# Attention's sixteen steps as eight batches of two on TensorE

## The chip, the cores and the metric

One Trainium2 chip; the kernel runs on all 8 of its cores, each on one of the 8 elements of the batch, with no traffic between cores. The time is the device time of the slowest core in microseconds. Before the change it is 63.24 us, the median of 3 runs (62.87 to 63.65).

## The reference

One transformer block on x (8, 256, 128), in float32:

```python
x = x + attn(layernorm(x), w_qkv, w_out)   # 16 heads of 64, causal, softmax(q k^T / 8)
x = x + ffn(layernorm(x), ...)
# ffn: h = layer_norm(x, ln1_g, ln1_b); h = h @ ternary(w1).T + b1; h = gelu(h) (exact)
#      h = layer_norm(h, ln2_g, ln2_b); out = h @ ternary(w2).T + b2      (hidden size 512)
# ternary(w): s = mean(|w|); round(w / s) clipped to -1..1, times s
```

## The kernel before, in words

A core holds its 256 rows of x as two tiles of 128. Heads go in pairs: 8 pairs of two heads of 64 fill the 128 partitions. Attention is 16 **steps** s: steps 0 to 7 are the pairs with the second tile of queries (256 keys), steps 8 to 15 the same pairs with the first tile (128 keys, as the mask is causal). All queues are written out by hand, each engine runs its own in order, and semaphores join them. What a step does:

- TensorE `scores(s)` (L710 to L723): two heads side by side in the array, 64 rows each; for steps 0 to 7 three products of rounded parts (hi x hi, lo x hi, hi x lo), for steps 8 to 15 one product of `qk_whole`, which GpSimd has joined (`join_qk`, L293). Both heads' scores go to banks 0 and 1 (in odd steps from 9 on to 4 and 6), so the scores of a step wait until the earlier ones are masked.
- VectorE `mask_and_max(s)` (L467): adds the mask and takes the negated maximum, one instruction for each head. ScalarE `exponential(s, h)` (L375): the exponential of each head with its sum. VectorE `invert(s)` (L477): the reciprocals. GpSimd `normalise(s)` (L286): the product with them, for both heads.
- TensorE `transpose_probs(s)` (L725), ScalarE `probsT_copy(s)` (L381), TensorE `weigh_values(s)` (L743; the heads side by side by columns, 64 each), VectorE `out_copy(s)` (L497), TensorE `project_out(s)` (L768), summed over the pairs in one bank for each tile.

Up to step 5 each step also projects q and k of a later pair (`project_qk`, `qk_high` on ScalarE, `qk_low` on VectorE), and up to step 2 a quarter of the values (`project_v`, `v_copy`). Before them stands the split of the weights into high and low parts (`w_high`, `q_low`, `k_low`, `v_high`, `v_low`).

The order is staggered: TensorE in slot i gives out scores(i), projections, project_out(i-4), weigh_values(i-3), transpose_probs(i-2). VectorE in slot i masks step i, then inverts step i-1, subtracts for a later pair, copies the value product of step i-3, and then does a share of the feed-forward work. That share is the sum of |w| (`weight_sum`), the scales, the rounding to ternary weights in three passes for each matrix (`ternary_round`, `_clip`, `_end`; L531 to L543), the sums for the second norm (`add_shift`), and the statistics of the first tile's second norm (`ln2`, `ln2_end`, `norm_h`), which step 7's projection releases. The power of that norm, `ln2_power(0)` (L313), stands on GpSimd behind the normalisation of step 12. The sequences of TensorE and VectorE after the 16 slots (L870 to L887 and L649 to L669) finish the last steps, then the feed-forward matmuls: up, gelu on ScalarE, the Gram matrix of the gelus for the norm's variance, down, and the output.

## Time and profile before

| | before |
|---|---|
| median of 3 runs | 63.24 us |
| the profiled execution | 62.38 us, its span 60.5 us (the slowest core; the others 59.7 to 60.3) |
| TensorE busy, share of the span | 87% in matmuls, 68% in weight loads |
| VectorE, ScalarE, GpSimd busy | 71%, 61%, 50% |
| chain that ended last, by engine | TensorE 46%, VectorE 22%, DMA 15%, ScalarE 2% |
| granted TensorE clock | full in every slice |

The span is from the first to the last instruction of the core; the time of the execution lies 1.9 us above it. In the profile PE is TensorE, PEld its weight loads, DVE VectorE, ACT ScalarE, POOL GpSimd, SP the queue of the transfers. Matmuls are pipelined: the duration of one is longer than the distance to the next, so a rate is read from starts. The same holds, by less, for the other engines. A line that begins with L is the line of the kernel.

### The profile page before, as it was taken

To read this page: it belongs to the slowest core of one execution; us is meant where nothing else is said; L and a number is where in the kernel's file an instruction comes from. 1 tells how busy PE (TensorE), PEld (TensorE's weight loads), DVE (VectorE), ACT (ScalarE), POOL (GpSimd) and SP (SyncE) were. 2 spreads that over 40 slices of the span, in tenths; PEclk is the share of its full clock that TensorE was granted. 3 is DMA by queue.
4 is the path that set the end of the run, shared out by engine and by line. 5 is a ranking of instruction groups with operands and counts; after the bars stand their busy time and mean duration, and the time that the engine had idled before them with its cause. 6 is when DMAs were issued, how large, how long until landed. Compare 5 with 4: busy or idle time off the path is not lost.

```text
span 60.5 us, 1253 instructions; the slowest of 8 cores (59.7 to 60.5 us)
## 1 busy us (share of the span) xinstructions
PE 52.6 (87%) x408; PEld 41.0 (68%) x408; DVE 42.7 (71%) x166; ACT 36.6 (61%) x117; POOL 30.4 (50%) x46
## 2 busy tenths in 40 slices
PE   0999978997789999999998997699999999699900
PEld 0999865666477869697775764466666768589900
DVE  0056448279997989559899999998577877563620
ACT  4302084499787797676875490987677966516100
POOL 5925014089988594738292477487465400303030
PEclk9999999999999999999999999999999999999999
DMA  0599999830000000000000000000000000000101
GB/s 0 141 140 226 319 344 268 276 144 11 0 0 0 0 16 0 5 0 0 0 0 0 11 0 0 0 0 0 0 0 0 0 11 0 0 0 0 41 2 43
DMA packets 1429, 3.02 MB, mean 50 GB/s; under 512 B 144, under 2 KB 912, under 8 KB 1424
## 3 DMA queue, kind: packets, MB, share of 16 engines
q1 hardware_dynamic: 1424, 2.96, 17.3%
q8 instruction: 3, 0.05, 0.3%
q14 instruction: 2, 0.02, 0.1%
HBM read 2.83 MB, written 0.13 MB: 49 GB/s over the span
## 4 chain that ended last, share of the span: by engine, by line
PE 46%; DVE 22%; DMA 15%; issue 5%; ACT 2%; SPq 2%; POOLq 1%; POOL 1%; DVEq 0%
DMA w_sb<-w_qkv 15%; PE bank L754 10%; PE bank L722 8%; PE bank L740 8%; PE bank L775 7%; DVE probs L472 5%; DVE tern L543 4%; DVE clipped L538 3%; PE bank L694 3%; DVE w_lo L436 3%; DVE rounded L533 2%; PE bank L802 2%; PE bank L695 2%; PE bank L696 2%; PE bank L810 2%
## 5 line engine op out<-in xcount | busy, mean ns | idle before, releaser
L290 POOL TENSOR_TENSOR probs<-probs,inv_total 128x512 f32<-128x512 f32 (+1 forms) x15 | 12.7, 845 | 11.4 <-DVE inv_total L479 11.4
L378 ACT ACTIVATE probs<-probs,neg_max 128x256 f32<-128x256 f32 (+1 forms) x32 | 14.6, 457 | 3.5 <-DVE neg_max L472 3.4
L472 DVE CUSTOM_DVE_ANT_0 probs<-bank,mask 128x256 f32<-128x256 f32 (+1 forms) x32 | 10.1, 350 | 1.6 <-PE bank L722 1.5
L386 ACT COPY probsT<-bank 128x256 f32<-128x256 f32 x24 | 8.0, 371 | 4.0 <-PE bank L740 3.9
L754 PE MATMUL bank<-probsT,v_sb 128*64 128x128 f32 x96 | 8.6, 288 | 0.0
L740 PE MATMUL bank<-ident,probs 128*128 128x128 f32 x48 | 8.4, 287 | 0.0
L775 PE MATMUL bank<-wo_sb,outT 128*128 128x128 f32 x32 | 7.0, 307 | 1.0 <-DVE outT L499 1.0
L824 PE MATMUL bank<-ident 128*128 128x128 f32 x32 | 6.2, 369 | 1.4 <-POOL ident L258 1.4
L824 PEld LDWEIGHTS bank<-ident 128*128 128x128 f32 x32 | 5.9, 281 | 1.4 <-POOL ident L258 1.4
L740 PEld LDWEIGHTS bank<-ident,probs 128*128 128x128 f32 x48 | 5.2, 142 | 2.2 <-issue 1.9
L463 DVE TENSOR_TENSOR qk_lo<-bank,qk_hi 128x512 fp32r<-128x512 f32 x7 | 4.8, 686 | 2.6 <-ACT qk_hi L366 2.5
L775 PEld LDWEIGHTS bank<-wo_sb,outT 128*128 128x128 f32 x32 | 4.8, 189 | 2.5 <-DVE outT L499 1.4
L296 POOL TENSOR_TENSOR qk_whole<-qk_hi,qk_lo 128x256 f32<-128x256 f32 x8 | 6.4, 811 | 0.0
L754 PEld LDWEIGHTS bank<-probsT,v_sb 128*64 128x64 f32 x96 | 4.9, 135 | 1.9 <-issue 0.2
L378 ACT ACTIVATION_READ_ACCUMULATOR probs<-probs,neg_max 128x1 f32 x32 | 6.1, 192 | 0.0
L499 DVE COPY outT<-bank 128x128 f32<-128x128 f32 x16 | 4.5, 284 | 2.2 <-PE bank L754 2.2
L351 ACT ACTIVATE w_hi<-w_sb 128x128 fp32r<-128x128 f32 (+2 forms) x6 | 2.6, 482 | 5.2 <-DMA w_sb<-w_qkv 5.2
L694 PE MATMUL bank<-xT_hi,w_hi 128*128 128x256 f32 x14 | 4.8, 342 | 0.6 <-DVE w_lo L436 0.4
L366 ACT CAST qk_hi<-bank 128x512 fp32r<-128x512 f32 x7 | 4.1, 583 | 1.5 <-PE bank L696 1.4
L275 POOL TENSOR_TENSOR w_lo<-w_sb,w_hi 128x128 fp32r<-128x128 f32 (+2 forms) x3 | 2.7, 912 | 3.6 <-ACT w_hi L351 3.5
L722 PE MATMUL bank<-qk_whole 64*128 64x128 f32 x32 | 3.9, 322 | 0.2 <-issue 0.2
L722 PE MATMUL bank<-qk_hi 64*128 64x256 f32 x16 | 3.1, 379 | 1.1 <-DVE neg_max L472 1.1
(102 smaller groups left out, 103.6 us busy)
## 6 DMA issues: line engine op xcount, KB each, us to landing
w_sb<-w_qkv SPq DMA_DIRECT2D x1, 768.0 KB, 9.1
w_sb<-w_qkv SPq DMA_DIRECT2D x1, 576.0 KB, 6.0
wo_sb<-w_out SPq DMA_DIRECT2D x1, 512.0 KB, 10.3
wf_sb<-w_ffn SPq DMA_DIRECT2D x1, 512.0 KB, 11.1
w_sb<-w_qkv SPq DMA_DIRECT2D x1, 192.0 KB, 3.1
x_sb<-x SPq DMA_DIRECT2D x1, 128.0 KB, 2.4
out<-y SPq DMA_DIRECT2D x2, 64.0 KB, 1.7
col_sb<-columns SPq DMA_DIRECT2D x1, 71.0 KB, 10.4
```

The lines of the kernel that those rows point to most:

```text
L290: nc.gpsimd.tensor_tensor(p_, p_, inv_total[:, s].unsqueeze(2).to_broadcast([P, 2, keys(s)]), ALU.mult).then_inc(probs_ready, 1)
L296: nc.gpsimd.tensor_tensor(qk_whole[:, p], qk_hi[:, p, :, 0:P].bitcast(F32), qk_lo[:, p, :, 0:P].bitcast(F32), ALU.add).then_inc(qk_joined, 1)
L378: nc.scalar.activation(p_, p_, ACT.Exp, bias=neg_max[:, s, h:h + 1], scale=-1.0, accum_out=total[:, s, h:h + 1]).then_inc(exp_done, 1)
L386: nc.scalar.copy(probsT[:, s, cols], ps_T[s][:, cols]).then_inc(probsT_ready, 1)
L463: nc.vector.tensor_tensor(qk_lo[:, p].rearrange("p c s -> p (c s)"), ps_qk(p), qk_hi[:, p].rearrange("p c s -> p (c s)").bitcast(F32), ALU ...
L472: nc.vector.tensor_tensor_reduce(out=probs[:, s, h, 0:k], in0=ps_score[s][h][:, 0:k], in1=mask[:, 2 * P - k:], scale=1.0, scalar=MASKED, o ...
L694: nc.tensor.matmul(ps, w_hi[:, p, c], xT_hi[:], start=True, stop=False)
L722: last = nc.tensor.matmul(ps_score[s][h][:, 0:k], a[d], c[d], start=n == 0, stop=n == len(terms) - 1)
L740: last = nc.tensor.transpose(ps_T[s][:, o:o + P], probs[:, s, h, kt * P:(kt + 1) * P], ident[:])
L754: last = nc.tensor.matmul(ps_out[s][d], v_sb[:, kt, p, d], probsT[:, s, (2 * kt + h) * P:(2 * kt + h + 1) * P], start=kt == 0, stop=kt == ...
L775: nc.tensor.matmul(ps_x1[f], outT[:, s], wo_sb[:, p], start=False, stop=p == PAIRS - 1).then_inc(x1_made, 1)
L824: nc.tensor.matmul(bank[1][:, 0:P], ident[:], ident[:], start=True, stop=True)
```

## The change

TensorE, VectorE and ScalarE go through the steps in 8 batches i of steps 2i and 2i+1. Scores of both steps lie side by side in the banks (columns by the parity of the step), and one semaphore step tells of both. On TensorE a batch gives out scores of both steps, projections of two pairs (batches 0 to 2), in batch 0 all the remaining value projections, then project_out of batch i-3, transposes of batch i-1, value products of batch i-2. On VectorE a batch masks both steps, subtracts for two pairs, inverts the sums of both steps and then copies the value products of batch i-2 in one instruction; the feed-forward shares are spread over the batches by new numbers. On ScalarE the exponentials of the first step, two casts, the exponentials of the second, then the transposed probabilities of batch i-1 (one copy for two steps with 128 keys). GpSimd keeps its order, but w2_gains, add_chunks are asked for one step later. The diff, cut to its core:

```diff
-        ps_score = [(bank[4], bank[6]) if s > PAIRS and s % 2 else (bank[0], bank[1]) for s in range(STEPS)]
-        ps_T = [bank[2 + s % 2] if s < PAIRS else bank[{STEPS - 2: 0, STEPS - 1: 1}.get(s, 2)] for s in range(STEPS)]
+        def score_columns(s):
+            pair = (bank[4], bank[6]) if s // 2 in (5, 7) else (bank[0], bank[1])
+            return [b[:, (s % 2) * keys(s):(s % 2 + 1) * keys(s)] for b in pair]
+        ps_score = [score_columns(s) for s in range(STEPS)]
+        ps_T = [bank[2 + s % 2] if s < PAIRS else bank[2][:, (s % 2) * S:(s % 2 + 1) * S] if s < STEPS - 2
+                else bank[s - STEPS + 2] for s in range(STEPS)]
...
                     join_qk(s + JOIN_AHEAD)
-                if s == PAIRS - 1:
+                if s == PAIRS:
                     w2_gains()
-                if s == PAIRS + 1:
+                if s == PAIRS + 2:
                     add_chunks()
-                if s == FFN_SLOT:
+                if s == STEPS - 4:
...
-                    cols = slice(2 * kt * P, 2 * (kt + 1) * P)
-                    nc.scalar.copy(probsT[:, s, cols], ps_T[s][:, cols]).then_inc(probsT_ready, 1)
+            def probsT_copy(i):
+                for s in steps_of(i):
+                    if i < HALF:
+                        act.wait_ge(probsT_made, s + 1)
+                        for kt in range(QT):
+                            cols = slice(2 * kt * P, 2 * (kt + 1) * P)
+                            nc.scalar.copy(probsT[:, s, cols], ps_T[s][:, cols]).then_inc(probsT_ready, 1)
+                    elif i == BATCHES - 1:
+                        act.wait_ge(probsT_made, s + 1)
+                        nc.scalar.copy(probsT[:, s, 0:S], ps_T[s][:, 0:S]).then_inc(probsT_ready, 1)
+                if HALF <= i < BATCHES - 1:
+                    act.wait_ge(probsT_made, 2 * i + 2)
+                    nc.scalar.copy(probsT[:, 2 * i:2 * i + 2, 0:S],
+                                   bank[2][:].rearrange("p (n k) -> p n k", n=2)).then_inc(probsT_ready, 1)
...
-            for i in range(STEPS):
-                if i + QK_AHEAD < PAIRS:
-                    qk_high(i + QK_AHEAD)
-                exponential(i, 0)
-                if T_LAG <= i < STEPS - 1:
-                    probsT_copy(i - T_LAG)
-                exponential(i, 1)
-                if i == STEPS - 1:
-                    probsT_copy(i - T_LAG)
-                if i < QT:
-                    v_copy(i)
-            for s in range(STEPS - T_LAG, STEPS):
-                probsT_copy(s)
+            for i in range(BATCHES):
+                a, z = steps_of(i)
+                if i == 0:
+                    v_copy(0)
+                for h in range(2):
+                    exponential(a, h)
+                if z + 2 < PAIRS:
+                    qk_high(a + 2)
+                    qk_high(z + 2)
+                for h in range(2):
+                    exponential(z, h)
+                if i == 0:
+                    v_copy(1)
+                else:
+                    probsT_copy(i - 1)
+            probsT_copy(BATCHES - 1)
...
+            def out_copy(i):
+                dve.wait_ge(out_made, i + 1)
+                nc.vector.tensor_copy(outT[:, 2 * i:2 * i + 2],
+                                      bank[5][:, 0:2 * P].rearrange("p (n q) -> p n q", n=2)).then_inc(outT_ready, 1)
+            def end_out_copy(s):
+                dve.wait_ge(out_made, out_copies(s + 1))
                 nc.vector.tensor_copy(outT[:, s], ps_out[s]).then_inc(outT_ready, 1)
...
             qk_low(0)
             qk_low(1)
             dve.wait_ge(consts, 2)
-            for i in range(STEPS):
-                mask_and_max(i)
+            for i in range(BATCHES):
+                a, z = steps_of(i)
+                mask_and_max(a)
+                mask_and_max(z)
                 if i == 0:
                     q_low(2)
-                else:
-                    invert(i - 1)
-                if i in ABS_SLOTS:
-                    weight_sum(ABS_SLOTS.index(i))
-                if i + QK_AHEAD < PAIRS:
-                    qk_low(i + QK_AHEAD)
-                if 1 <= i <= QT:
-                    v_copy(i + 1)
-                if i == SCALE_SLOT:
+                if z + 2 < PAIRS:
+                    qk_low(a + 2)
+                    qk_low(z + 2)
+                if i < BATCHES - 1:
+                    invert(a)
+                if i == 0:
+                    v_copy(2)
+                    v_copy(3)
+                if i < BATCHES - 1:
+                    invert(z)
+                if i >= 2:
+                    out_copy(i - 2)
+                if i == 1:
+                    weight_sum(0)
+                    weight_sum(1)
+                if i == 2:
                     weight_means()
-                if i >= PV_LAG:
-                    out_copy(i - PV_LAG)
-                if i == SCALE_SLOT:
                     weight_scales()
-                if i == PAIRS - 2:
                     ternary_round(1)
+                if i == 3:
                     ternary_clip(1)
-                if i == PAIRS - 1:
                     ternary_end(1)
+                if i == 4:
                     ternary_round(0)
-                if i == PAIRS:
+                    add_shift(0)
+                if i == 5:
                     ternary_clip(0)
+                    add_shift(1)
+                if i == 6:
                     ternary_end(0)
-                if i in SHIFT_SLOTS:
-                    add_shift(SHIFT_SLOTS.index(i))
-                if i == FFN_SLOT - 1:
                     ln2(0)
-                if i == FFN_SLOT:
                     ln2_end(0)
-                if i == FFN_SLOT + 2:
+                    add_shift(2)
+                    add_shift(3)
+                if i == BATCHES - 1:
                     norm_h(0)
+            invert(STEPS - 2)
             end_normalise(STEPS - 1)
+            out_copy(BATCHES - 2)
             affine_h(0)
             sum_bias()
-            for s in range(STEPS - PV_LAG, STEPS):
-                out_copy(s)
+            for s in steps_of(BATCHES - 1):
...
-            def scores(s):
-                p, k = s % PAIRS, keys(s)
-                pe.wait_ge(qk_ready, p + 2)
-                if s >= 1:
-                    pe.wait_ge(scores_masked, 2 * s if s <= PAIRS else 2 * s - 2)
-                if s < PAIRS:
-                    rows = slice(tile_of(s) * P, (tile_of(s) + 1) * P)
-                    terms = [(a[:, p, 0, rows], c[:, p, 1]) for a, c in ((qk_hi, qk_hi), (qk_hi, qk_lo), (qk_lo, qk_hi))]
-                else:
...
@@ -833,32 +872,39 @@
             keep_warm(WARM[2])
             project_qk(1)
             project_v(0)
-            for i in range(STEPS):
+            for i in range(BATCHES):
                 scores(i)
-                if i + QK_AHEAD < PAIRS:
-                    project_qk(i + QK_AHEAD)
-                if i < 2 * QT - 1:
-                    project_v(i + 1)
-                if i >= X1_LAG:
-                    project_out(i - X1_LAG)
-                if i >= PV_LAG:
-                    weigh_values(i - PV_LAG)
-                if i == SCALE_SLOT:
+                if i < HALF - 1:
+                    project_qk(2 * i + 2)
+                    project_qk(2 * i + 3)
+                if i == 0:
+                    for j in range(1, 2 * QT):
+                        project_v(j)
+                if i == 2:
                     weight_totals()
-                if i >= T_LAG:
-                    transpose_probs(i - T_LAG)
-                if i == FFN_SLOT + 3:
-                    transpose_h(0)
-                    w2_sums()
-            project_out(STEPS - 4)
+                if i >= 3:
+                    for s in steps_of(i - 3):
+                        project_out(s)
+                if i >= 1:
+                    for s in steps_of(i - 1):
+                        transpose_probs(s)
+                if i >= 2:
+                    for s in steps_of(i - 2):
+                        weigh_values(s)
+            transpose_h(0)
+            w2_sums()
+            for s in steps_of(BATCHES - 3):
+                project_out(s)
             transpose_probs(STEPS - 2)
+            for s in steps_of(BATCHES - 2):
+                weigh_values(s)
             transpose_probs(STEPS - 1)
-            weigh_values(STEPS - 3)
             up(0, (0,))
             weigh_values(STEPS - 2)
+            for s in steps_of(BATCHES - 2):
+                project_out(s)
             weigh_values(STEPS - 1)
```

## Rows read from the trace of the kernel before

**Rows 1.** Busy time of each engine by stretch: us, busy (instructions), clock, DMA, GB/s.

```profile
35.00:40.00 5.00, 4.01 (x38) 2.71 (x38) 4.96 (x18) 3.17 (x15) 3.24 (x4) 1.00 0.00 0
40.00:45.00 5.00, 5.00 (x42) 3.26 (x40) 3.89 (x24) 3.82 (x16) 3.30 (x7) 1.00 0.00 0
```

**Rows 2.** TensorE in order of time, early step: start, us, engine, line, operation, shapes.

```profile
22.30 0.28 PE L722 MATMUL bank<-qk_lo,qk_hi 64*128 64x256 f32 x2
22.42 0.28 PE L722 MATMUL bank<-qk_hi,qk_lo 64*128 64x256 f32 x2
22.63 0.39 PE L694 MATMUL bank<-xT_hi,w_hi 128*128 128x256 f32 x1
```

**Rows 3.** TensorE in order of time, one late step.

```profile
43.15 0.49 PE L722 MATMUL bank<-qk_whole 64*128 64x128 f32 x4
43.57 0.49 PE L775 MATMUL bank<-wo_sb,outT 128*128 128x128 f32 x2
43.98 0.44 PE L754 MATMUL bank<-probsT,v_sb 128*64 128x128 f32 x4
44.35 0.44 PE L740 MATMUL bank<-ident,probs 128*128 128x128 f32 x2
44.72 0.49 PE L722 MATMUL bank<-qk_whole 64*128 64x128 f32 x4
```

**Rows 4.** VectorE's groups by form: count, busy us, mean ns, idle before and releaser.

```profile
L463 DVE TENSOR_TENSOR qk_lo<-bank,qk_hi 128x512 fp32r<-128x512 f32 x7 | 4.8, 686 | 2.6 <-ACT qk_hi L366 2.5
L499 DVE COPY outT<-bank 128x128 f32<-128x128 f32 x16 | 4.5, 284 | 2.2 <-PE bank L754 2.2
...
L436 DVE SCALAR_TENSOR_TENSOR w_lo<-w_sb,w_hi 128x512 fp32r<-128x512 f32 x1 | 1.6, 1627 | 0.0
...
L511 DVE TENSOR_REDUCE abs_sum<-wf_sb 128x1 f32<-128x512 f32 x2 | 1.3, 663 | 0.0
```

**Rows 5.** ScalarE's groups by form.

```profile
L378 ACT ACTIVATE probs<-probs,neg_max 128x256 f32<-128x256 f32 x16 | 8.2, 513 | 1.0 <-DVE neg_max L472 1.0
...
L378 ACT ACTIVATE probs<-probs,neg_max 128x128 f32<-128x128 f32 x16 | 6.4, 402 | 2.5 <-DVE neg_max L472 2.5
L378 ACT ACTIVATION_READ_ACCUMULATOR probs<-probs,neg_max 128x1 f32 x32 | 6.1, 192 | 0.0
L366 ACT CAST qk_hi<-bank 128x512 fp32r<-128x512 f32 x7 | 4.1, 583 | 1.5 <-PE bank L696 1.4
```

**Rows 6.** VectorE in order of time, the first step's masks.

```profile
12.51 0.69 DVE L463 TENSOR_TENSOR qk_lo<-bank,qk_hi 128x512 fp32r<-128x512 f32 x1 [1.52 <-ACT qk_hi L366]
13.12 0.41 DVE L472 CUSTOM_DVE_ANT_0 probs<-bank,mask 128x256 f32<-128x256 f32 x1
...
13.46 0.42 DVE L472 CUSTOM_DVE_ANT_0 probs<-bank,mask 128x256 f32<-128x256 f32 x1
```

**Rows 7.** VectorE's ternary work and GpSimd beside it, in order of time.

```profile
34.11 0.47 DVE L533 TENSOR_SCALAR rounded<-wf_sb,scale 128x512 f32<-128x512 f32 x1
...
35.19 1.29 DVE L538 TENSOR_SCALAR clipped<-rounded 128x512 f32<-128x512 f32 x1
...
35.16 1.04 POOL L290 TENSOR_TENSOR probs<-probs,inv_total 128x512 f32<-128x512 f32 x1 [1.25 <-DVE inv_total L479]
36.15 1.22 POOL L303 TENSOR_TENSOR w_gain<-tern,gc 128x512 f32<-128x512 f32 x1
```

**Rows 8.** VectorE in order of time, step 14's first mask.

```profile
45.26 0.29 DVE L472 CUSTOM_DVE_ANT_0 probs<-bank,mask 128x128 f32<-128x128 f32 x1 [0.15 <-PE bank L722]
45.48 0.08 DVE L472 DVE_READ_ACCUMULATOR2_ANT neg_max<- 128x1 f32 x1
45.48 0.28 DVE L472 CUSTOM_DVE_ANT_0 probs<-bank,mask 128x128 f32<-128x128 f32 x1
```

**Rows 9.** GpSimd in order of time, from step 12's normalisation to the power.

```profile
44.35 0.61 POOL L290 TENSOR_TENSOR probs<-probs,inv_total 128x256 f32<-128x256 f32 x1 [1.19 <-DVE inv_total L479]
44.92 0.60 POOL L316 TENSOR_TENSOR r<-var,neg_half 128x1 f32<-128x1 f32 x1
```

**Rows 10.** ScalarE in order of time, the first tile's gelus.

```profile
52.10 1.14 ACT L392 ACTIVATE gT<-bank,col_sb 128x128 f32<-128x128 f32 x4 [1.18 <-PE bank L802]
```

More of the change, by code:

```diff
@@ L40, in build_block @@
     STEPS = QT * PAIRS
+    BATCHES = STEPS // 2
     HALF = PAIRS // 2
@@ L50, in keys, with steps_of, probsT_copies, out_copies @@
         return P * (tile_of(s) + 1)
-    def key_tiles(steps):
-        return sum(keys(s) for s in range(steps)) // P
+    def steps_of(i):
+        return 2 * i, 2 * i + 1
+    def probsT_copies(steps):
+        return 2 * min(steps, PAIRS) + max(0, min(steps, STEPS - 2) - PAIRS) // 2 + max(0, steps - STEPS + 2)
+    def out_copies(steps):
+        return min(steps, STEPS - 2) // 2 + max(0, steps - STEPS + 2)
     x_tiles = x.rearrange("(q p) e -> p q e", p=P)
@@ L141, in build_block @@
         ps_v = [bank[n] for n in (3, 5, 7, 3)]
-        ps_out = [bank[{STEPS - 2: 6, STEPS - 1: 4}.get(s, 5)][:, 0:P] for s in range(STEPS)]
+        ps_out = [bank[{STEPS - 2: 6, STEPS - 1: 4}.get(s, 5)][:, (s % 2) * P:(s % 2 + 1) * P] for s in range(STEPS)]
         ps_x1 = [bank[7][:, 0:P], bank[3][:, 0:P]]
@@ L148, in build_block @@
         ps_down = [bank[6][:, 0:E], bank[7][:, 0:E]]
-        ps_abs = bank[5][:, P:P + 2]
+        ps_abs = bank[7][:, P:P + 2]
         ps_w2 = bank[7][:, 2 * P:]
@@ L706, in project_v, with scores @@
                 nc.tensor.matmul(ps_v[j][:], xT_hi[:, rows], w_lo[:, pairs, 2], start=False, stop=True).then_inc(v_made, 1)
-            def scores(s):
-                p, k = s % PAIRS, keys(s)
-                pe.wait_ge(qk_ready, p + 2)
-                if s >= 1:
-                    pe.wait_ge(scores_masked, 2 * s if s <= PAIRS else 2 * s - 2)
-                if s < PAIRS:
-                    rows = slice(tile_of(s) * P, (tile_of(s) + 1) * P)
-                    terms = [(a[:, p, 0, rows], c[:, p, 1]) for a, c in ((qk_hi, qk_hi), (qk_hi, qk_lo), (qk_lo, qk_hi))]
-                else:
-                    pe.wait_ge(qk_joined, p + 1)
-                    terms = [(qk_whole[:, p, 0], qk_whole[:, p, 1])]
-                for n, (a, c) in enumerate(terms):
-                    for h in range(2):
-                        d = slice(h * D, (h + 1) * D)
-                        last = nc.tensor.matmul(ps_score[s][h][:, 0:k], a[d], c[d], start=n == 0, stop=n == len(terms) - 1)
+            def scores(i):
+                pe.wait_ge(qk_ready, min(2 * i + 3, PAIRS + 1))
+                if i > 0:
+                    pe.wait_ge(scores_masked, 4 * i if i <= HALF else 4 * (i - 1))
+                for s in steps_of(i):
+                    p, k = s % PAIRS, keys(s)
+                    if s < PAIRS:
+                        rows = slice(tile_of(s) * P, (tile_of(s) + 1) * P)
+                        terms = [(a[:, p, 0, rows], c[:, p, 1]) for a, c in ((qk_hi, qk_hi), (qk_hi, qk_lo), (qk_lo, qk_hi))]
+                    else:
+                        pe.wait_ge(qk_joined, p + 1)
+                        terms = [(qk_whole[:, p, 0], qk_whole[:, p, 1])]
+                    for n, (a, c) in enumerate(terms):
+                        for h in range(2):
+                            d = slice(h * D, (h + 1) * D)
+                            last = nc.tensor.matmul(ps_score[s][h], a[d], c[d], start=n == 0, stop=n == len(terms) - 1)
                 last.then_inc(scores_made, 1)
```

41 lines of the change are left out of this document (16 added, 25 removed).

## The prediction

> **What bounds the kernel now.** I read the chain of waits first, then the busy times by stretch, then each engine's order of time. Of the span the chain lies for 46% on TensorE and for 22% on VectorE (the table of the page). In 40 to 45 us TensorE has no gap and VectorE and ScalarE have some; in 35 to 40 VectorE is full [rows 1]. Inside TensorE's groups two matmuls follow each other in 0.12 us, but from the last scores to the first projection it is 0.21, and the first of a group costs extra again [rows 2]. A late step takes 1.57 us for four groups [rows 3]. In each group 0.22 us is streaming (four pieces at 0.11, or two pairs side by side), so about 0.17 of each 0.37 to 0.42 comes with the change of how the array is divided (64 by 128 for scores, whole for projections and transposes, 128 by 64 for values). That is what the change can save: four changes a step become three a batch, 0.17 x 5 = 0.85 us per two steps.
>
> **Why it is not all gained.** Up to batch 4 the scores share two banks, so scores of batch i+1 wait for both masks of batch i (later for those of batch i-1), and in every batch the masks wait for VectorE, which is in order. Before, VectorE inverted step s-1 only after masking s, when the exponentials were long done. Now both inversions of a batch stand in the same batch as its masks, ahead of the copy of the values and of all feed-forward work. So VectorE waits for four exponentials that begin after its first mask, and the next batch's masks are behind this.
>
> Prices: a mask 0.34 us from start to start early [rows 6] and 0.22 late [rows 8], and 0.1 more until ScalarE begins (0.08 of it the read of the minimum, [rows 8]); an exponential 0.50 early and 0.40 late, 0.19 for reading its accumulator [rows 5]; cast or subtraction of a projected pair 0.49 and 0.60 from start to start (busy 0.58 and 0.69) [rows 4, 5]. The copy of two value products is not in the trace: no less than the copy of one (0.28), no more than two of them; I take the 0.34 of a mask of the same 256 columns. GpSimd's normalisation 1.04 early, 0.61 late [rows 7, 9]. From an early batch's first mask to the end of its second inversion: 0.45 + 4 x 0.50 + 0.2 (the last accumulator read, and the inversion) = 2.65 us, plus 0.98 for the two casts while there are projections left; late 0.32 + 4 x 0.40 + 0.2 = 2.1.
>
> One more price matters. A VectorE operation from SBUF to SBUF alone took 0.47 us for 512 columns, the next one 1.29, and it ended 0.28 after GpSimd's normalisation did [rows 7]: it waits for GpSimd's running instruction, runs, and the next of GpSimd's waits in turn. The Trainium skill says so (SBUF — State Buffer, section "SBUF: two separate sides": the pair of ports shared by VectorE and GpSimd is an exclusive lock for the whole instruction); the trace agrees, and the rule speaks against this change, as each piece of ternary work now stands just behind two inversions that have set GpSimd going; by it the waits below add up to 2.5 us, without it to none (the first rival).
>
> **The batches**, each by the start of its first mask.
> - Batch 0. Scores now wait for the second pair's subtraction, 12.51 to 13.20 [rows 6], not the first's. 0.1 to start, twelve matmuls (five pitches 0.12 and 0.1 extra, 0.3 for the last): first mask at 14.3, against 13.12. Bounds of the loss: 0 to 1.4.
> - Then four masks 1.38, q_low of the last piece (0.69 as a plain subtraction of that size, 1.63 as measured beside GpSimd [rows 4]; I take 0.8, GpSimd being nearly done), two subtractions 1.2, two copies of the same size 1.2, inversions 0.15: batch 1 at 19.0.
> - Batch 1: 3.65 as above, two weight sums 1.25 [rows 4]: batch 2 at 23.9.
> - Batch 2: 3.65, copy 0.34, means and scales 0.6, the rounding, held by GpSimd until about 29.1: batch 3 at 29.4.
> - Batch 3: 2.7, copy 0.34, the clip waits for the normalisation of step 7 (33.35) and runs 0.28, the end 0.33: batch 4 at 34.0, where step 8's mask, behind the rounding of 34.11 [rows 7], began at 34.5.
> - Batch 4: 2.1, 0.34; the rounding waits for w2_gains (till 37.15, [rows 7] for its size), the shift for the normalisation of step 9: batch 5 at 38.15.
> - Batch 5: 2.45, then 1.15 for clip and shift beside the chunk sums: batch 6 at 41.75.
> - Batch 6: 2.45, ternary_end 0.3, ln2 and ln2_end 0.7, two shifts 0.5: step 14's mask at 45.75, against 45.26 [rows 8].
>
> So the loop comes out 0.5 us late: TensorE's saved changes become idle time in front of it. Its own sums are shorter throughout: batch 4 needs 0.44 for scores, 0.44 for projections, 0.88 for transposes 6 and 7, 0.88 for values 4 and 5 and three changes, 3.15 us; batches 5 and 6, as steps with half the keys come in, 2.7 and 2.3; where VectorE and ScalarE take 4.15, 3.6 and 4.0.
>
> **The end** loses more. ln2_power(0) stands on GpSimd after the normalisation of step 12 and ahead of that of 13, as before, but ln2_end(0) now comes behind ternary_end in batch 6. Variance at 45.25, power 0.60 [rows 9], normalisation 13 over at 46.5: TensorE waits from 45.15 to 46.55 for transpose 13. After it the two value products end at 47.5, VectorE copies them (47.85), only then norm_h(0) (48.3), and TensorE waits again at transpose_h(0). From there w2_sums 0.43, projections 10 and 11 0.44, transpose 14 0.22, values 12 and 13 0.6: 50.2. Their copy is ahead of affine_h on VectorE: 51.0, and TensorE, with transpose 15 done, waits. Then up, values 14, projections 12 and 13, values 15, up, projections 14 and 15 and the last two ups: ten pieces of 0.22 and four changes at 0.17, 53.9. The gelus began at 52.10 [rows 10]. Against before the batch leaves here six steps' work after the last masks where there were fewer; without the waits the same work would end at 52.6. The rest (gelu, Gram, down, output) is unchanged and shifts whole; nothing covers it.
>
> Sum: the last up at +1.8 us. Against the profiled execution: span 60.5 becomes 62.3, its time 62.38 becomes 64.2. The median of the runs is 0.86 above the profiled one; 63.24 + 1.8 = **65.0 us**.
>
> Edits at nothing: the fewer copies of probsT (they stand on ScalarE behind the exponentials, off VectorE's path); join_qk of GpSimd, which is ahead of need; the abs sums' bank; SP's queue, on which nothing moves. Without the idle time of GpSimd between inversions the joins would delay normalisations by their own length. What is moved ahead on TensorE (v projections, 2.1 us all in batch 0) lies in the wait for batch 1's subtractions, and queues nothing critical behind it.
>
> **Rivals.**
> - *The loop's waits are smaller* (0.31): VectorE finds the ports free, since an operation may come in ahead of GpSimd's. Of the 2.5 us of waiting that I counted in batches 2 to 5, all would go: step 14's first mask at 43.25, 2.0 ahead of before, and the end's 1.3 still lost: -0.7. Half of it gone: +0.55. Time 62.5 to 64.1. For it: the one operation at 0.47. Against: the other with 1.29 [rows 7].
> - *TensorE sets the pace of the late batches* (0.11, faster). The place is batches 4 to 6, the point is where VectorE's part of a batch gets below TensorE's 2.3 to 3.15. Then 8.15 instead of 11.75 us, step 14 masked at 42.1, 3.1 ahead of before; the end costs its 0.5 to 1.3: 61.0. Against: four exponentials and the mask alone are 2.1. For: TensorE is the only engine without a gap now [rows 1]. The Trainium skill (TensorEngine Tiling (Array Packing), "Key Properties": changing the tiling mode drains TensorE) would promise this gain; the pitches of [rows 2] agree that each change costs, and by that rule alone, at 0.17 x 5 for each of eight pairs, the time would be 56.4.
> - *Everything waits more* (0.10): q_low is again 1.63 (+0.8), and a normalisation that comes behind a join delays transposes 0.5 more in all: +3.1, 66.3.
> - That the order is not what the words say is excluded: the diff writes each queue out.
>
> **Numbers.** The forecast (0.48) has its own range 64.1 to 66.2. Two per cent, what a measurement of this kernel can tell from no change, is 1.26 us. Slower is the forecast and the third rival: 0.58; within 2% the first: 0.31; faster the second: 0.11. The range leaves out the faster tail and the far end of the slow one: 62.5 to 66.2.
>
> **What would show it.** First mask at 14.3; masks of steps 4, 8 and 14 at 23.9, 34.0 and 45.8; idle time of VectorE at the reciprocals of odd steps with ScalarE as releaser, near 1 us a batch late; TensorE idle before scores and before transpose 13 and the projections, its busy share well below the 87% of now; the ternary operations at 0.8 to 1.3 us. It is wrong if the late batches come every 3.2 us or less, or if ln2_power does not hold the normalisation of step 13.

## The result, and the profile after

The changed kernel takes 68.52 us (median of 6 runs, 67.63 to 69.94), the kernel before 63.05 (6 runs, 62.34 to 63.65): a ratio of 1.084 with an interval of 1.075 to 1.094. It is slower, as forecast, but by 5.5 us and not by 1.8, and 68.52 lies beyond the 66.2 at which the range ended. Ratios and intervals, here and below, are of the fast executions alone (a slow one lies over 1.5% above the fastest of its kernel, or one die of it lags over 1% behind the other at a lower clock), while medians are of all, so that a ratio can differ from the quotient of two medians. The profiled execution took 67.63 us. Its page, with TensorE's share (87% before) and the line of granted clock in 40 slices of the span (all nines before):

```profile
span 65.8 us, 1236 instructions; the slowest of 8 cores (63.0 to 65.8 us)
...
PE 51.7 (79%) x408; PEld 42.7 (65%) x408; DVE 41.8 (64%) x159; ACT 34.8 (53%) x114; POOL 29.5 (45%) x46
...
PEclk9999999955999999999999999999999559999999
...
DVE 25%; PE 25%; ACT 22%; DMA 13%; issue 5%; POOL 3%; SPq 2%; POOLq 1%; DVEq 0%
```

The chain of waits has left TensorE: 46% of it lay there before, 25% now, and ScalarE, which had 2%, has 22%. The waits after, grouped by who waits for whom (idle us, number of waits, longest), say how:

```profile
ACT probs L387 <- DVE neg_max L493: 11.9, 8, 3.0
PEld bank L777 <- POOL probs L299: 3.7, 4, 1.5
DVE inv_total L500 <- ACT probs L387: 3.6, 7, 0.8
```

VectorE waits at the reciprocals for ScalarE, ScalarE waits for the next masks, TensorE waits for normalised probabilities. That is the mechanism which the prediction named. The clock is new. Span and mean granted clock of three of the cores:

```profile
core 0: 63.1 us, clock 1.000
...
core 4: 65.8 us, clock 0.948
...
core 6: 63.0 us, clock 1.000
```

Cores 0 and 6 kept the full clock, the five that are not shown stand at 0.973 or 0.974, and core 4, the page's core, at 0.948. So I read two cores beside each other: core 4, which sets the time, and core 0 at full clock, which shows the order of work alone. First mask of the even steps 0, 2, ... 14 and first gelu, us:

| | 0 | 2 | 4 | 6 | 8 | 10 | 12 | 14 | gelu |
|---|---|---|---|---|---|---|---|---|---|
| before, core 0 | 13.02 | 17.78 | 22.42 | 28.58 | 34.19 | 38.53 | 41.57 | 44.95 | 51.79 |
| predicted | 14.3 | 19.0 | 23.9 | 29.4 | 34.0 | 38.15 | 41.75 | 45.75 | 53.9 |
| after, core 0 | 13.47 | 18.35 | 23.12 | 30.23 | 34.74 | 38.60 | 42.04 | 46.03 | 54.76 |
| after, core 4 | 14.24 | 19.87 | 24.67 | 31.78 | 36.30 | 40.15 | 43.59 | 47.59 | 57.49 |

One batch is far off: from batch 2 to batch 3 it took 7.11 us on both cores, for 5.5 in the sum. Batches 3 to 6 took 4.51, 3.86, 3.44 and 3.99 on core 0, for 4.6, 4.15, 3.6 and 4.0. And from the mask of step 14 to the gelu core 0 took 8.73 (8.15 in the sum, 6.84 before), core 4 9.90.

**The long batch.** VectorE of core 4 in order of time:

```profile
28.28 0.40 DVE L521 COPY outT<-bank 128x256 f32<-128x256 f32 x1
...
28.87 0.36 DVE L552 TENSOR_SCALAR gc<-col_sb,inv_scale 128x2 f32<-128x2 f32 x1
29.15 0.77 DVE L554 TENSOR_SCALAR gc<-col_sb,inv_scale 128x4 f32<-128x4 f32 x1
29.83 1.08 DVE L555 TENSOR_SCALAR gc<-col_sb,inv_scale 128x4 f32<-128x4 f32 x1
30.83 1.03 DVE L560 TENSOR_SCALAR rounded<-wf_sb,scale 128x512 f32<-128x512 f32 x1
31.78 0.41 DVE L493 CUSTOM_DVE_ANT_0 probs<-bank,mask 128x256 f32<-128x256 f32 x1
```

and GpSimd beside it:

```profile
28.17 1.04 POOL L299 TENSOR_TENSOR probs<-probs,inv_total 128x512 f32<-128x512 f32 x1 [1.38 <-DVE inv_total L500]
29.17 0.72 POOL L305 TENSOR_TENSOR qk_whole<-qk_hi,qk_lo 128x256 f32<-128x256 f32 x1
29.85 1.04 POOL L299 TENSOR_TENSOR probs<-probs,inv_total 128x512 f32<-128x512 f32 x1
30.85 0.73 POOL L305 TENSOR_TENSOR qk_whole<-qk_hi,qk_lo 128x256 f32<-128x256 f32 x1
```

Read the ends: 29.21, 29.89, 30.89, 31.58 on GpSimd; 29.23, 29.92, 30.91, 31.86 on VectorE. Each of VectorE's four operations ends just behind one of GpSimd's, whatever its length: two or four columns took 0.36 to 1.08 us, and the 1.03 of the rounding is no longer than the 1.08 of four columns. In this stretch they alternate, one for one. My sum had this for the rounding, and 0.6 for everything between the copy and it.

**The clock.** By stretch, the columns of [rows 1], core 4:

```profile
30.00:35.00 5.00, 2.87 (x33) 2.06 (x32) 4.05 (x14) 2.77 (x12) 2.97 (x4) 1.00 0.00 0
...
40.00:45.00 5.00, 3.84 (x42) 2.89 (x42) 3.76 (x23) 3.21 (x15) 2.58 (x5) 1.00 0.00 0
45.00:50.00 5.00, 3.09 (x31) 2.13 (x26) 3.41 (x18) 3.11 (x14) 1.78 (x3) 1.00 0.00 0
50.00:55.00 5.00, 4.52 (x25) 3.15 (x25) 2.26 (x9) 1.34 (x4) 0.61 (x1) 0.66 0.00 0
```

In 40 to 45 us TensorE was busy for 5.00 us before [rows 1] and is for 3.84 now; after a stretch with 3.09 of 5 us it has a mean clock of 0.66. The stretch with 2.87, in the long batch, was followed by no drop on any core of this execution: a thin stretch can bring the clock down, but need not. Core 5 in 50 to 52 us:

```profile
50.00:52.00 2.00, 2.00 (x10) 1.55 (x10) 0.47 (x3) 0.03 (x1) 0.03 (x1) 0.50 0.00 0
```

That is the lower of its two levels, 1.2 instead of 2.4 GHz, just where all the rest waits for TensorE. Back on core 4, TensorE in order of time, with the two waits ahead of the drop and a group of four projections in it and behind it:

```profile
48.34 0.44 PE L777 MATMUL bank<-ident,probs 128*128 128x128 f32 x2 [1.27 <-POOL probs L299]
...
50.20 0.33 PE L832 MATMUL bank<-ident,hn 128*128 128x128 f32 x1 [0.84 <-DVE hn L610]
...
50.86 1.06 PE L813 MATMUL bank<-wo_sb,outT 128*128 128x128 f32 x4
...
56.38 0.62 PE L813 MATMUL bank<-wo_sb,outT 128*128 128x128 f32 x4
```

In the profiled execution six of eight cores have it between about 49.5 and 53 us, one also earlier. Over the six executions 13 of 48 cores kept the full clock (median span 63.4 us), 25 dropped once (64.9), 10 twice (66.55). So a drop costs some 1.5 us; counted from each core's first mask, so that a late start doesn't enter, the five cores with one drop in the profiled execution took 1.1 to 1.5 us more than cores 0 and 6. Before, 188 of 216 cores in all executions shown kept it (60.2, 60.3 and 60.4 in three sessions). The kernel's time is that of the slowest of eight.

### The profile page after: what moved, and what is told of

It reads as the page before. It is cut to its first block, busy times and chain, and to the rows that moved or that the text cites. A ratio compares the mean times of both kernels' runs of the same rounds, so it can differ in the third digit from the quotient of the medians.

```text
span 65.8 us, 1236 instructions; the slowest of 8 cores (63.0 to 65.8 us)
## 1 busy us (share of the span) xinstructions
PE 51.7 (79%) x408; PEld 42.7 (65%) x408; DVE 41.8 (64%) x159; ACT 34.8 (53%) x114; POOL 29.5 (45%) x46
## 4 chain that ended last, share of the span: by engine, by line
DVE 25%; PE 25%; ACT 22%; DMA 13%; issue 5%; POOL 3%; SPq 2%; POOLq 1%; DVEq 0%
ACT probs L387 17%; DMA w_sb<-w_qkv 13%; PE bank L791 4%; ACT qk_hi L375 4%; PE bank L759 3%; DVE outT L521 3%; PE bank L813 3%; DVE rounded L560 3%; DVE probs L493 3%; DVE clipped L565 3%; PE bank L777 2%; PE bank L841 2%; DVE abs_sum L538 2%; PE bank L730 2%; DVE gc L555 2%
## 5 line engine op out<-in xcount | busy, mean ns | idle before, releaser
L493 DVE CUSTOM_DVE_ANT_0 probs<-bank,mask 128x256 f32<-128x256 f32 (+1 forms) x32 | 9.5, 350 | 1.7 <-PE bank L759 1.5
L791 PE MATMUL bank<-probsT,v_sb 128*64 128x128 f32 x96 | 7.7, 294 | 0.0
L813 PE MATMUL bank<-wo_sb,outT 128*128 128x128 f32 x32 | 5.8, 309 | 1.8 <-DVE outT L521 1.8
L791 PEld LDWEIGHTS bank<-probsT,v_sb 128*64 128x64 f32 x96 | 5.4, 143 | 1.6 <-issue 1.3
L305 POOL TENSOR_TENSOR qk_whole<-qk_hi,qk_lo 128x256 f32<-128x256 f32 x8 | 5.8, 731 | 0.0
L500 DVE RECIPROCAL inv_total<-total 128x2 f32<-128x2 f32 x15 | 2.4, 162 | 3.9 <-ACT probs L387 3.6
L325 POOL TENSOR_TENSOR r<-var,neg_half 128x1 f32<-128x1 f32 x2 | 1.1, 570 | 8.3 <-DVE var L605 8.3
L521 DVE COPY outT<-bank 128x256 f32<-128x256 f32 x7 | 2.9, 410 | 2.9 <-PE bank L791 2.9
L397 ACT COPY probsT<-bank 128x256 f32<-128x256 f32 x16 | 4.7, 373 | 0.0
```

Source lines behind the costliest of these rows:

```text
L305: nc.gpsimd.tensor_tensor(qk_whole[:, p], qk_hi[:, p, :, 0:P].bitcast(F32), qk_lo[:, p, :, 0:P].bitcast(F32), ALU.add).then_inc(qk_joined, 1)
L397: nc.scalar.copy(probsT[:, s, cols], ps_T[s][:, cols]).then_inc(probsT_ready, 1)
L493: nc.vector.tensor_tensor_reduce(out=probs[:, s, h, 0:k], in0=ps_score[s][h][:, 0:k], in1=mask[:, 2 * P - k:], scale=1.0, scalar=MASKED, o ...
L521: nc.vector.tensor_copy(outT[:, 2 * i:2 * i + 2], bank[5][:, 0:2 * P].rearrange("p (n q) -> p n q", n=2)).then_inc(outT_ready, 1)
L791: last = nc.tensor.matmul(ps_out[s][d], v_sb[:, kt, p, d], probsT[:, s, (2 * kt + h) * P:(2 * kt + h + 1) * P], start=kt == 0, stop=kt == ...
L813: nc.tensor.matmul(ps_x1[f], outT[:, s], wo_sb[:, p], start=False, stop=p == PAIRS - 1).then_inc(x1_made, 1)
```

## Experiments

My theory (A): +3.2 us at full clock (60.2 to 63.4) comes from VectorE's order, namely its small operations between GpSimd's (batch 2), its waits at reciprocals, and the end; the rest comes from clock drops that TensorE's waits bring. Rivals: (B) the order of the batches is at fault, so that inversions must lag by a batch; (C) the clock explains all; (D) the saved changes of tiling mode were never worth what I had taken. Unless said otherwise each edit is made to the kernel after. Medians are of 4 to 13 runs.

**The clock alone.** Short matmuls that nobody reads are put where TensorE waits; the second kernel has only those at the end.

```
+           keep_warm(5)                # ahead of the first scores (first kernel only)
            for i in range(BATCHES):
...
                    for s in steps_of(i - 1):
+                       if s == STEPS - 3:
+                           keep_warm(5)
                        transpose_probs(s)
...
+           keep_warm(3)
            transpose_h(0)
```

> The changed kernel, with TensorE kept busy in its three longest waits: five multiplications of the identity ahead of the first scores, five ahead of transpose 13, three ahead of transpose_h(0), all into a bank nobody reads then. Theory (order and clock): cores whose granted clock stayed at 1.0 had a span of 63.1 us, the slowest 65.8 with 0.948; if the waits brought the clock down, it stays at 1.0 on all cores here, spans are 63.1 to 63.6, the median is 65.5 to 66.2, some 2.5 below the changed kernel. Rival (the whole 5.4 us is waits on the order, the clock goes down in any case): clock 0.95 to 0.97 as before, median 68.5 or above.

> The changed kernel, with TensorE kept busy in the two waits of the end alone (ahead of transpose 13 and of transpose_h(0)). In the changed kernel's profile six of eight cores had a granted clock of 0.5 from about 49.5 to 53 us, one also from 13 to 16.5. Theory (the waits of batch 7 bring the clock down, and this is the part that hits nearly every execution): no core below 1.0 after 46 us, cores at 0.973 only by the opening; median 67.3 to 67.8, as with both. Rival (the idle opening prepares it): clock down at the end as before, 68.5.

67.51 us, ratio 1.068 (1.058 to 1.077), and 67.02 us, 1.063 (1.053 to 1.073). In the first 23 of 32 cores keep the full clock and none drops twice; in the second, where the opening is as it was, 17 of 32, and 6 drop twice. Core 4 of the first, the stretches where it had dropped:

```profile
45.00:50.00 5.00, 4.85 (x39) 4.06 (x38) 3.97 (x20) 2.37 (x10) 1.65 (x3) 1.00 0.02 3
50.00:52.00 2.00, 1.82 (x17) 1.21 (x16) 1.08 (x5) 0.52 (x2) 0.14 (x1) 1.00 0.00 0
```

Eight short matmuls at the end do away with the drop there, on all eight cores of both profiled executions, and both intervals lie below 1.084, though the first overlaps that of after (from 1.075). But cores at full clock take 63.8, no less than the 63.4 of after: C falls. The fillers take 1.0 to 1.5 us off the median of 68.52, not all that lies beyond +3.2. In the first kernel core 7 still dropped at 14 to 18 us, and core 1, at full clock, began its first mask only at 15.76. In the second, cores 1 and 2 dropped at 34 to 39 us, where no filler stands and where the profiled execution of the kernel after has no drop, behind the thin stretch of the long batch. Core 1:

```profile
35.00:38.00 3.00, 3.00 (x23) 2.52 (x21) 1.69 (x12) 2.21 (x11) 1.06 (x2) 0.50 0.02 5
```

The fillers were forecast to bring the median to 65.5 to 66.2 (first) and the drops to the opening alone (second). Neither came so.

**The three small operations in another place.** The gains `gc` move from batch 2 to between the second mask and the first inversion of batch 3, where VectorE would wait for exponentials and GpSimd was expected to be idle.

```
                mask_and_max(z)
+               if i == 3:
+                   gains()             # taken out of weight_scales()
```

> The changed kernel, with only the three small gain operations (gc1, gc2; 0.36, 0.77 and 1.08 us in the changed kernel, 0.22 each before) moved from batch 2 behind the second inversion to batch 3 between the masks and the first inversion, where GpSimd is idle. Theory (they waited for GpSimd's instruction in the port both use): each takes 0.22 us again, batch 3 starts 1.6 us earlier against the masks of batch 2, median 66.9. Rival (transpose 5 or the scores hold batch 3 anyway): they take 0.22, but the masks of step 6 come at most 0.5 us earlier, median 68.

67.59 us, 1.049 (1.038 to 1.060); at full clock 62.2 (17 of 40 cores), 1.2 less than after. Core 4, VectorE, then GpSimd:

```profile
28.12 0.50 DVE L563 TENSOR_SCALAR rounded<-wf_sb,scale 128x512 f32<-128x512 f32 x1
...
29.92 0.31 DVE L555 TENSOR_SCALAR gc<-col_sb,inv_scale 128x2 f32<-128x2 f32 x1
30.15 0.77 DVE L557 TENSOR_SCALAR gc<-col_sb,inv_scale 128x4 f32<-128x4 f32 x1
30.84 0.22 DVE L558 TENSOR_SCALAR gc<-col_sb,inv_scale 128x4 f32<-128x4 f32 x1
...
32.33 1.19 DVE L568 TENSOR_SCALAR clipped<-rounded 128x512 f32<-128x512 f32 x1
...
30.17 0.72 POOL L305 TENSOR_TENSOR qk_whole<-qk_hi,qk_lo 128x256 f32<-128x256 f32 x1
```

The third takes 0.22: GpSimd is idle by then. The middle one still waited for GpSimd's join, which ended at 30.89, and the first, by 0.1, for the normalisation ahead of that. On core 0 batch 2 to 3 falls from 7.11 to 4.74 us, of which the next gives back 0.85 (5.36 for 4.51).

**The same operations in the kernel before**, behind the inversion and the copy of the next step:

```
                if i == SCALE_SLOT:
                    weight_scales()
+               if i == SCALE_SLOT + 1:
+                   gains()
```

> The kernel before, with only the three gain operations moved from slot 5, where GpSimd was idle, to slot 6 behind inversion 5 and the copy of values, where GpSimd normalises. Theory (an operation of VectorE from SBUF waits for GpSimd's running instruction, however few columns it has): one or two of them take 0.5 to 1.0 us and not 0.22, the rest of slot 6 comes up to 1.3 us later, median 63.3 to 64.5. Rival (their length in the changed kernel came from something else of the batches): 0.22 each, 63.2.

63.86 us, 1.018 (1.008 to 1.029); full clock 60.8 for the 60.3 of the same session. Core 0 of the kernel before, one of the three for comparison, then of this one VectorE and GpSimd:

```profile
28.10 0.22 DVE L527 TENSOR_SCALAR gc<-col_sb,inv_scale 128x4 f32<-128x4 f32 x1
...
29.69 0.79 DVE L528 TENSOR_SCALAR gc<-col_sb,inv_scale 128x2 f32<-128x2 f32 x1
30.39 0.77 DVE L530 TENSOR_SCALAR gc<-col_sb,inv_scale 128x4 f32<-128x4 f32 x1
31.08 0.22 DVE L531 TENSOR_SCALAR gc<-col_sb,inv_scale 128x4 f32<-128x4 f32 x1
...
29.41 1.04 POOL L290 TENSOR_TENSOR probs<-probs,inv_total 128x512 f32<-128x512 f32 x1 [1.36 <-DVE inv_total L479]
30.41 0.73 POOL L296 TENSOR_TENSOR qk_whole<-qk_hi,qk_lo 128x256 f32<-128x256 f32 x1
```

Two of three are held, and the third, behind the last GpSimd instruction, is not. A cost, 0.5 us here, comes back without any batches: it belongs to the place behind an inversion.

**All of VectorE's SBUF work in the idle places.** Weight sums, means, the gains, rounding, clip, end and ln2 stand between the second mask and the first inversion, some of them a batch later; the shifts stay and add_shift(0) also waits for its ternary weights (here, in the lag and in the two last kernels).

```
                mask_and_max(z)
+               if i == 1: weight_sum(0); weight_sum(1)
+               if i == 2: weight_means(); weight_scales()
+               if i == 3: gains(); ternary_round(1)
+               if i == 4: ternary_clip(1); ternary_end(1)
+               if i == 5: ternary_round(0); ternary_clip(0)
+               if i == 6: ternary_end(0); ln2(0); ln2_end(0)
```

> The changed kernel, with the feed-forward shares of VectorE (weight sums, scales, ternary passes, ln2) moved from behind the inversions to between the second mask and the first inversion, where VectorE waits for exponentials and GpSimd is idle; the four add_shifts stay behind. Theory (the same-batch inversion leaves waits that this work can fill, and the port wait goes): ternary operations 0.4 us each, batches 1.0 to 1.6 us shorter where they were held, median 65.5 to 66.5. Rival (the first inversion, now later, delays normalisation and transposes as much as is won): median 68 to 69.

63.57 us (61.76 to 66.56, 11 runs), 0.989 (0.978 to 1.001), so not told apart from the kernel before; at full clock 59.6, which is 3.8 below after. Step 14 is masked at 42.64 on core 0. VectorE and two stretches of core 4:

```profile
30.69 0.47 DVE L563 TENSOR_SCALAR rounded<-wf_sb,scale 128x512 f32<-128x512 f32 x1
...
33.20 0.43 DVE L568 TENSOR_SCALAR clipped<-rounded 128x512 f32<-128x512 f32 x1
33.67 0.43 DVE L573 TENSOR_SCALAR tern<-clipped 128x512 f32<-128x512 f32 x1
```

```profile
30.00:35.00 5.00, 4.97 (x56) 3.95 (x56) 3.67 (x18) 4.22 (x19) 3.40 (x5) 1.00 0.01 3
...
40.00:45.00 5.00, 3.86 (x37) 2.75 (x38) 4.00 (x23) 3.72 (x16) 1.95 (x4) 1.00 0.00 0
```

No ternary pass is held (the middle gain and a shift still are), and TensorE has almost no gap in 30 to 35 us, though it waits again in 40 to 45. On core 0 the stretch from the first mask to that of step 14 takes 28.42 us, for 32.56 after and 31.93 before, while the end is as long as after. So moving VectorE's work takes back more than the 3.2 us lost at full clock, as theory A wants; part of that is waiting which the kernel before had too (below). B falls, since the inversions are where the change put them.

**The ternary passes and shifts moved so in the kernel before**, from behind its inversions to behind its mask:

```
                mask_and_max(i)
+               (ternary_round, ternary_clip, ternary_end, add_shift: same slots)
                if i == 0:
                    q_low(2)
                else:
                    invert(i - 1)
```

> The kernel before, with its ternary passes and add_shifts moved from behind the inversion and the copy of values to between the masks and the inversion of the step before, where GpSimd is idle. Theory A (the gain of the best kernel over the one before comes from this place, not from the batches): six passes at 0.4 us and not 0.5 to 1.3, the stretch from 30 to 38 us 2 to 3 us shorter, span 57.5 to 58.5, median 60.5 to 61.5. Theory B (without batches the inversion that now comes later holds normalisation and transposes): the passes are short, but the span is 59.5 to 60.

62.64 us, 0.988 (0.975 to 1.000); full clock 59.3 for the 60.3 of the same session, just below the 59.5 to 60 of theory B, not the 57.5 to 58.5 of A. On core 0 four of the six passes take 0.43 to 0.48 us, and two are still held (0.97 and 0.87). So some 1.0 us of the previous gain has nothing to do with batches.

**Inversions a batch late**, as rival B wants: batch i inverts the sums of i-1, and the value products go ahead of the transposes.

```
+               if i > 0:
+                   invert(a - 2)
+                   invert(z - 2)
```

> The changed kernel, with the inversions as before the change: those of batch i-1 behind the masks of batch i, with nothing between; so that VectorE never waits for exponentials. TensorE's batches stay, but value products come ahead of transposes, since these now wait for a normalisation that starts later. Theory (the wait for the exponentials in the same batch is the loop's length): VectorE has no wait with ScalarE as releaser, but transposes wait for two normalisations (2.3 us early, 1.3 late) after the masks, so the loop is about 0.6 us shorter for a pair in the late batches and as long in the early ones; full-clock span 62 to 63. Rival (one batch of two steps is too coarse for either order, and the wait only moves to TensorE): span 63 or more, TensorE waiting for GpSimd 1 us a batch and more.

74.24 us (no interval). 24 of 32 cores have a clock of 0.96 or less, and the three at full clock take 68.9 us, for 63.4 after and the 62 to 63 expected. Waits of core 2:

```profile
PEld bank L777 <- POOL probs L299: 13.3, 14, 1.9
...
DVE probs L493 <- PE bank L759: 10.0, 7, 3.3
```

Transposes wait 13.3 us for normalisations that now all start late. The inversions in the same batch are no fault in themselves; with one batch of lag on TensorE they are needed.

**The changes of tiling mode alone.** In the kernel before, transposes go ahead of value products, so that they follow the projections in the same mode:

```
+               if i >= T_LAG:
+                   transpose_probs(i - T_LAG)
                if i >= PV_LAG:
                    weigh_values(i - PV_LAG)
...
-               if i >= T_LAG:
-                   transpose_probs(i - T_LAG)
```

> The kernel before, with only TensorE's order in a slot changed: transposes ahead of value products, so that projections and transposes, both over the whole array, follow each other, three changes of division in a slot and not four. Theory (each change costs 0.17 us and TensorE sets the pace from 17 to 30 and from 38 to 52 us): a late step 1.40 us and not 1.57, some 12 steps times 0.17, span 58.5, median 61.2. Rival (the copies of the values come later and another engine sets the pace): no change, 63.0.

62.80 us, 0.983 (0.972 to 0.994); full clock 59.9 for 60.2. Scores of two neighbouring late steps and VectorE's copy between them, core 0:

```profile
43.60 0.49 PE L722 MATMUL bank<-qk_whole 64*128 64x128 f32 x4
...
45.07 0.49 PE L722 MATMUL bank<-qk_whole 64*128 64x128 f32 x4
...
43.71 0.29 DVE L499 COPY outT<-bank 128x128 f32<-128x128 f32 x1 [0.47 <-PE bank L754]
```

A late step takes 1.47 us for the 1.57 of [rows 3]. So the change saved is worth 0.10 us there, not 0.17. One change fewer in each of 16 steps would be 2.7 us at 0.17 and 1.6 at 0.10; 0.3 come out at full clock. VectorE now waits 3.3 us in all for value products, 2.2 before. D holds: what TensorE saves others don't follow. The Trainium skill (TensorEngine Tiling (Array Packing), "Key Properties") has each change drain TensorE; the pitches of [rows 2] agree, the span hardly moves.

**The end alone.** ln2_power(0) behind the normalisation of step 13, norm_h(0) ahead of the copy of batch 5, affine_h(0) ahead of that of batch 6:

```
-               if s == STEPS - 4:
+               if s == STEPS - 3:
                    ln2_power(0)
...
+               if i == BATCHES - 1:
+                   norm_h(0)
                if i >= 2:
                    out_copy(i - 2)
...
+           affine_h(0)
            out_copy(BATCHES - 2)
```

> The changed kernel, with three places of the end undone: ln2_power(0) on GpSimd behind the normalisation of step 13 and not 12, norm_h(0) ahead of the copy of values 10 and 11, affine_h(0) ahead of the copy of values 12 and 13. Theory (on cores at full clock the gelus begin 8.7 us after step 14's first mask, where 6.84 were measured before, and these three waits are 1.3 of it): transpose 13 comes 1.1 us earlier, 8.7 becomes 7.4 to 7.6, spans at full clock 61.9, median 1.2 us below the changed kernel. Rival (the piled-up work of TensorE after the last masks is what counts): 8.7 becomes 8.2 at best.

65.97 us, the kernel before 63.41 in the same session (no interval); 24 of 32 cores at full clock, 62.2 us for 63.4. TensorE of core 2:

```profile
46.11 0.60 PE L777 MATMUL bank<-ident,probs 128*128 128x128 f32 x4
...
48.64 0.33 PE L832 MATMUL bank<-ident,hn 128*128 128x128 f32 x1 [1.35 <-DVE hn L610]
```

The wait at transpose 13 is gone, the one at the transpose of h is longer (1.35 for 0.84). With that one wait of 1.35 us no core of the profiled execution dropped at this place. On core 0 the end takes 6.77 us instead of 8.73 (6.84 before the change); step 14's mask comes 4.3 us after step 12's instead of 4.0, which gives 0.3 back. The three places are a real cost of the change, 1.2 us at full clock; the session of the kernel after is another one, and the kernel before differed by 0.2 us between them.

**Together.** The fill, with the weight sums put back behind the inversions of batch 1 (in f1_fill they had held a subtraction), w2_gains and add_chunks of GpSimd one normalisation later, and the three edits of the end; the second kernel adds five short matmuls ahead of the first scores and one ahead of transpose_h(0).

```
-               if s == PAIRS:
+               if s == PAIRS + 1:
                    w2_gains()
-               if s == PAIRS + 2:
+               if s == PAIRS + 3:
                    add_chunks()
```

> The fill kernel (shares of VectorE between masks and inversions) with what its trace shows besides: weight sums back behind the inversions of batch 1 (they held the subtractions and the scores by 1.2 us), w2_gains and add_chunks behind both normalisations of their batch, and the three places of the end as in the run with the changed end. Theory: full-clock span 59.4 becomes 57.4 to 58.0, median 61.2 to 61.8, 2 to 3% faster than the kernel before. Rival (the pieces were hidden by each other): span 59.

> The same kernel with TensorE kept busy in two waits: five multiplications of the identity ahead of the first scores, one ahead of transpose_h(0). Theory (a core whose clock goes down loses 1.5 us, and in the fill kernel a third of the cores showed 0.945 to 0.973): cores at 1.0 throughout, median 0.7 us below the run without. Rival (the clock goes down on other waits too): no difference.

61.54 us (60.85 to 62.04) and 61.27 us (60.76 to 61.57), for 63.41 before; the second's ratio is 0.971 (0.960 to 0.982): faster than both kernels, though the interval leaves open whether by 2% against the one before. The two can't be told from each other by their times; 23 and 27 of 32 cores keep the full clock (all 32 were expected of the second), with 57.9 and 58.0 us. The page of the second:

```profile
span 58.9 us, 1261 instructions; the slowest of 8 cores (57.2 to 58.9 us)
...
PE 50.1 (85%) x420; PEld 42.3 (72%) x420; DVE 39.3 (67%) x159; ACT 34.7 (59%) x114; POOL 29.4 (50%) x46
```

VectorE is busy for 39.3 us instead of 41.8 with the same 159 instructions: 2.5 us of its busy time had been waiting for GpSimd. Of the 2.4 us against before at full clock (58.0 for the 60.4 of the same session), moved passes alone gave 1.0 in the old order. The other 1.4 are the batches, the end and GpSimd's two moves together; how they share it wasn't measured.

## Why the prediction was wrong

Its sign and its mechanism held; two terms failed, and one was missing.

- **First scores at 14.3.** 14.24 on core 4, 13.47 on core 0. That 14.24 meets 14.3 is partly luck: core 4's subtraction ended at 12.71, not 13.20, and its clock fell during the scores, so that the mask came 1.53 us behind the subtraction, for 1.20 on core 0 and 1.1 in the sum. The loss itself was sound: the median of the eight cores went from 12.93 to 13.96, 1.0 us for the 1.2 forecast. q_low took 0.70 on core 4 and 1.05 on core 0 (0.8 in the sum), and the two-value copy had 0.41 busy for a pitch priced at 0.34. Core 0 alone lost only 0.45 us in the opening.
- **"Means and scales 0.6" in batch 2 failed.** I let only the rounding wait for GpSimd. The three gains ahead of it took 0.36, 0.77 and 1.08 us. Batch 2 came out 1.6 us longer than the sum, and g1_gains took 2.4 us out of it. The price had been set by the number of columns, though [rows 7] already had an operation whose duration was set by GpSimd. The Trainium skill (SBUF — State Buffer, "SBUF: two separate sides") calls the shared ports a lock held for the whole instruction. The trace agrees, down to two columns, though the first gain, which came late in GpSimd's instruction, waited for only the rest of it.
- **Batches 3 to 6** gave 15.80 us on core 0 for 16.35 in the sum. The waits at reciprocals and the held passes were sized well. That leaves core 0's loop at +0.63 against before, opening apart.
- **The end was short by 0.6.** Normalisation 13 behind ln2_power(0), and norm_h(0) behind the copy, came where the sum had them: transpose 13 0.74 us after step 14's mask (0.8 in the sum), transpose_h(0) 2.61 after it (2.6). The first up came 0.27 later than worked out, and from there to the gelu the pieces took 3.2 us for 2.9. Against before the end lost 1.9 us, the largest part of core 0's 2.97 (0.45 + 0.63 + 1.89).
- **The clock was no term at all**, and this put the time far out of the range; the +3.2 us of the full clock alone would have given 66.3, just beyond its edge. My third rival ("everything waits more", 66.3) added 1.3 us to waits and kept TensorE at full speed. I had forecast its idle time before transpose 13 and transpose_h(0), saw a clock of 1.00 in [rows 1], and did not ask what those gaps would do to it. 35 of 48 cores dropped, each drop 1.5 us. The Trainium skill (TensorE: Matmul & The Clock Gate, "Part 1: The HAM clock gate") says that the clock which is granted depends on how busy TensorE has been of late. The traces agree: the drop follows the waits and goes when fillers or the moved work take their place (w1_warm, t1_tail). Why one core drops and its neighbour with the same waits doesn't stays open.
- **Sum:** +3.2 us at full clock. 2.3 remain to the +5.5 of the medians; the fillers gave back 1.0 and 1.5 of them. The rest goes with drops elsewhere (in the opening, and at 34 to 39 us in w2_warm_tail) and with cores that begin late; since the slowest of eight counts, such things add up, but this was argued and not tried by itself.
- **Rivals.** "The loop's waits are smaller" is out: on core 0 the two roundings and the two clips took 1.03, 0.96, 1.18 and 0.65 us for a length of 0.43 to 0.47; only the two ternary ends came through free. "TensorE sets the pace of the late batches" is false for this kernel. Where VectorE's passes lie in GpSimd's idle time it comes nearer, but is not shown there either: in f1_fill the late batches take 3.50, 3.30 and 3.15 us on core 0, for TensorE's own 3.15, 2.7 and 2.3. A change of tiling mode was priced at 0.17 us, and s1_swap shows 0.10; as the sum turned that saving into idle time, the time forecast doesn't hang on it.

## What to carry to other kernels

Cost a VectorE operation on SBUF by where GpSimd stands when it comes, not by its columns: behind an operation that releases GpSimd even four columns can pay for a whole GpSimd instruction each, and the same work placed after the masks costs its own length once GpSimd has finished. Where a change gives TensorE new waits, add the clock as a term, ask which stretch runs right behind them, and count over all cores, as the slowest one sets the time. When a change cuts an engine's work, look first for who would follow: here 0.10 us off a late step of TensorE brought 0.3 us in all.

## What the runs showed of the hardware

- A 128x4 tensor_scalar took 0.22 us with GpSimd idle and 0.77 to 1.08 with GpSimd's instructions back to back; in the stretch shown the engines alternate, VectorE's operation ending 0.02 to 0.3 us behind GpSimd's.
- TensorE's granted clock fell to 0.50 (1.2 GHz) after a stretch in which it was busy for 3.09 of 5 us, though the single waits shown there are 1.27 and 0.84 us. Four projections then took 1.06 us for 0.62. Eight short matmuls there held it at 1.00, and with a single wait of 1.35 us in place of the two it held without any (t1_tail).
- Cores with the same program and the same waits differed: 13 of 48 never dropped.
